# Relational graph layer on one core: H made beside relations 1 to 6 instead of 0 to 5

**Profile.** How to read it: one execution, slowest core, us unless ns; L and a number is a source line. 1 busy time by engine, 2 the same in 40 slices (tenths; PEclk the granted TensorE clock), 3 DMA queues, 4 the chain that set the end, 5 groups by cost and what they waited for, 6 DMA issues and landing times.

```text
span 442.0 us, 8122 instructions
## 1 busy us (share of the span) xinstructions
PE 433.3 (98%) x2294; PEld 218.3 (49%) x2294; DVE 266.6 (60%) x682; ACT 196.4 (44%) x421; POOL 153.7 (35%) x153
## 2 busy tenths in 40 slices
PE   8999999999999999999999999999999999999995
PEld 5445545555555454445544544544554454545444
DVE  4988889888989997245453335454444434443054
ACT  5477677776776563332233143133223213411333
POOL 5146676666762000342143035115205313420000
PEclk9999999999999999999999999999999999999999
DMA  7825232233123325113103201410420110192111
GB/s 276 298 56 115 95 122 37 108 98 120 46 101 103 118 46 141 30 41 122 35 16 108 56 15 39 125 30 23 125 41 18 39 30 15 39 129 48 31 45 72
DMA packets 37500, 34.80 MB, mean 79 GB/s; under 512 B 30319, under 2 KB 30700, under 8 KB 35422
## 3 DMA queue, kind: packets, MB, share of 16 engines
q1 hardware_dynamic: 32414, 29.62, 24.9%
q10 hardware_dynamic: 2592, 4.72, 3.7%
q0 software_dynamic: 2464, 0.11, 0.5%
HBM read 26.49 MB, written 1.38 MB: 63 GB/s over the span
## 4 chain that ended last, share of the span: by engine, by line
PE 88%; DVE 7%; issue 1%; DMA 1%; ACT 1%; SPq 1%; DVEq 0%; ACTq 0%
PE bank L981 42%; PE bank L1101 34%; PE bank L1128 5%; PE bank L1022 4%; PE bank L1045 2%; DVE oh L832 1%; DMA Hb<-in_xt_dram 1%; DVE oh L827 1%; DVE Hb L890 1%; PE bank L1053 1%; DVE whl L718 1%; SPq L308 0%; SPq L305 0%; DVE XT L705 0%; SPq L304 0%
## 5 line engine op out<-in xcount | busy, mean ns | idle before, releaser
L981 PE MATMUL bank<-whl,XT 128*128 128x512 f16 x960 | 224.4, 379 | 0.3 <-ACT bank L583 0.3
L1101 PE MATMUL bank<-Hb 128*128 (+1 forms) x700 | 161.8, 379 | 0.0
L981 PEld LDWEIGHTS bank<-whl,XT 128*128 128x128 f16 x960 | 91.6, 97 | 98.2 <-ACT bank L583 0.5
L1101 PEld LDWEIGHTS bank<-Hb 128*128 128x128 f16 x700 | 68.1, 98 | 74.2
L448 POOL DMA_INDIRECT table<-code_i,table_at x76 | 75.8, 997 | 44.1 <-issue 44.1
L827 DVE TENSOR_TENSOR oh<-iota,edges 128x768 f16<-128x768 f16 x40 | 38.2, 956 | 66.8 <-PE bank L1022 66.8
L414 POOL TENSOR_TENSOR Hb<-t,Hb 128x512 f32 x30 | 42.6, 1421 | 79.3 <-ACT Hb L560 79.3
L832 DVE TENSOR_SCALAR oh<-iota,edges 128x210 f16<-128x210 f16 x240 | 67.0, 348 | 0.0
L424 POOL TENSOR_TENSOR whl<-wf,whl 128x512 f16<-128x512 f32 x24 | 28.1, 1170 | 101.8 <-ACT whl L538 101.8
L560 ACT ACTIVATE Hb<-t 128x512 f32 x30 | 18.9, 630 | 93.7 <-DVE t L786 93.7
L786 DVE SCALAR_TENSOR_TENSOR t<-bias,bank 128x512 f32<-128x512 f32 x30 | 20.6, 686 | 61.0 <-PE bank L981 61.0
(11 more groups left out here) (93 smaller groups left out, 233.0 us busy)
## 6 DMA issues: line engine op xcount, KB each, us to landing
wf<-in_w_dram SPq DMA_DIRECT2D x16, 1024.0 KB
bias<-in_b_dram ACTq DMA_DIRECT2D x17, 256.0 KB, 3.2
table<-code_i,table_at POOLq DMA_INDIRECT x76
wf<-in_w_dram SPq DMA_DIRECT2D x2, 512.0 KB, 7.1
Hb<-in_x_dram SPq DMA_DIRECT2D x1, 1024.0 KB
out_dram<-Hb SPq DMA_DIRECT2D x4, 256.0 KB
Hb<-in_xt_dram SPq DMA_DIRECT2D x3, 320.0 KB, 5.3
wf<-in_w_self_dram SPq DMA_DIRECT2D x3, 256.0 KB, 5.6
```

The lines of the kernel that those rows point to most:

```text
L981: last = nc.tensor.matmul(dest[:, :], XT[:, k, xh, m * P:(m + 1) * P], whl[:, wslot, wh, k * D:(k + 1) * D], start=(k, xh, wh) == mm[0] an ...
L1101: last = nc.tensor.matmul(bank[nb][:, :], lhs[:, kb, nb * P:(nb + 1) * P], Hb[:, ds(slot + d, 1), kb, hl, :].rearrange("p a d -> p (a d)") ...
```

**Starting point.**

| what | value |
|---|---|
| time, median of 3 runs | 443.65 us (443.4 to 443.77) |
| the profiled execution: time, span | 444.05 us, 442.0 us |
| TensorE (PE) busy | 433.3 us, 98% |
| VectorE (DVE) busy | 266.6 us, 60% |
| ScalarE (ACT) busy | 196.4 us, 44% |
| GpSimd (POOL) busy | 153.7 us, 35% |
| chain of work that ended last | PE 88%, DVE 7% |

**Task.**

```python
h_self = x @ W_self.T + b_self
H_all = einsum('rod,nd->rno', W_rel, x) + b_rel[:, None, :]      # 16 x 625 x 512
agg = segment_sum(H_all[rel, tails], heads) + segment_sum(H_all[rel + R, heads], tails)
out = layernorm(x + relu(h_self + agg))
```

**Patch.** Six of the sixteen H were made beside relations 0 to 5, in the second half of each (steps 10, 12, 14, 16, 18 of 20). Now they are made beside relations 1 to 6, at steps 3, 7, 11, 15 and 19; the units stay at steps 1, 5, 9, 13 and 17. The loops over pairs of relations become a first relation, a loop of two pairs, and two relations behind it, and the load of x for the end is issued ahead of relation 6's transposes, on an earlier count. In the first seeded group ScalarE takes the row of room ahead of the bias load that waits for all of h_self. Ahead of the loop VectorE empties the first bank of h_self before it splits the last quarter of the first W.

```diff
--- before.py
+++ after.py
@@ -102,9 +102,9 @@
 
 
 
-A_SLOTS = [1, 5, 9, 13, 17]
-P2 = [("a", A_SLOTS.index(s)) if s in A_SLOTS else ("h", (s - 10) // 2) if s >= 10 and s % 2 == 0 else None
-      for s in range(20)]
+
+
+P2 = [(None, ("a", s // 4), None, ("h", s // 4))[s % 4] for s in range(20)]
 
 
 SORTED_AT = QUADS
@@ -341,27 +341,26 @@
                 load_w_early(W_SEEDED + 2)
                 transpose(rnd * UPR + NB - 1, NB - 1, 0)
 
-                def relation(k, par, load):
+                def relation(i, par, load=None):
+
                     for hb in range(NB):
-                        transpose(rnd * UPR + k * (2 * NB) + (par * NB + NB + hb), hb, 1 - par)
+                        transpose(rnd * UPR + i * NB + (NB + hb), hb, 1 - par)
                     if load:
-
-                        load_w((k * 2 + (SLOTS + 3 + par)) % SINGLES, 1 - par, w_lp,
-                               rnd * (W_POOL * KD) + (k * (2 * KD) + ((SLOTS + 1 + par - W_SEEDED) * KD + 1)))
-
-
+                        k, odd = load
+                        load_w((k * 2 + (SLOTS + 3 + odd)) % SINGLES, 1 - odd, w_lp,
+                               rnd * (W_POOL * KD) + (k * (2 * KD) + ((SLOTS + 1 + odd - W_SEEDED) * KD + 1)))
+
+                relation(0, 0)
                 with sp.Fori(0, 2) as k:
-                    relation(k, 0, True)
-                    relation(k, 1, True)
-                relation(2, 0, False)
-                relation(2, 1, False)
-
-
-                sp.wait_ge(h_mm, rnd * GPR + GPR + NB)
+                    relation(k * 2 + 1, 1, (k, 0))
+                    relation(k * 2 + 2, 0, (k, 1))
+                relation(R - 3, 1)
+
+                sp.wait_ge(h_mm, rnd * GPR + (SLOTS + R - 4) * NB + NB + 1)
                 sp.dma_start(xn[:, 0:NB - 1, :],
                              x[0:(NB - 1) * P, :].rearrange("(m p) d -> p m d", p=P)).then_inc(xn_in, 16)
                 sp.dma_start(xn[0:LASTP, NB - 1, :], x[(NB - 1) * P:N, :]).then_inc(xn_in, 16)
-                relation(3, 0, False)
+                relation(R - 2, 0)
                 for at, m, low, high in OUT_ROWS:
                     sp.wait_ge(o_done, rnd * NB + ENDS.index(m) + 1)
                     sp.dma_start(out[at:at + high - low, :], o[low:high, m, :]).then_inc(out_done, 16)
@@ -606,11 +605,12 @@
                 for n in range(SEEDED):
                     G, gg = n // (2 * NB), n % (2 * NB)
                     if n == 0:
+                        take_room(1)
                         load_bias(rnd, 1)
                     if n % NB == 2 and n // NB + 2 <= W_SEEDED:
                         load_bias(rnd, n // NB + 2)
                     w_high(rnd, G, gg, scaled=False, bias_k=None)
-                    if 2 * n + 1 < PAIRS:
+                    if 0 < 2 * n < PAIRS - 1:
                         take_room(2 * n + 1)
                     if n + SEED_LEAD < SEEDED:
                         seed(n + SEED_LEAD)
@@ -629,20 +629,24 @@
                 take_acc(rnd, NB - 1)
                 unit_out(rnd * UPR + NB - 1, NB - 1, 0)
 
-                def relation(i, k, par, with_h):
+                def relation(i, par, single=None):
+
                     for what, j in filter(None, P2):
                         if what == "a":
                             unit_out(rnd * UPR + (i + 1) * NB + j, j, 1 - par)
-                        elif with_h:
-                            gg = par * NB + j
+                        elif single:
+                            k, odd = single
+                            gg = odd * NB + j
                             w_scale(rnd, k + SLOTS // 2, gg)
                             w_high(rnd, k + SLOTS // 2, gg)
-                            high(rnd * GPR + k * (2 * NB) + SLOTS * NB + gg, k * 2 + par, gg, j)
-
-                with act.Fori(0, 3) as k:
-                    relation(k * 2, k, 0, True)
-                    relation(k * 2 + 1, k, 1, True)
-                relation(R - 2, 3, 0, False)
+                            high(rnd * GPR + k * (2 * NB) + SLOTS * NB + gg, k * 2 + odd, gg, j)
+
+                relation(0, 0)
+                with act.Fori(0, 2) as k:
+                    relation(k * 2 + 1, 1, (k, 0))
+                    relation(k * 2 + 2, 0, (k, 1))
+                relation(R - 3, 1, (2, 0))
+                relation(R - 2, 0, (2, 1))
 
 
                 act.wait_ge(xn_in, rnd * 32 + 32)
@@ -764,10 +768,11 @@
             dve.wait_ge(x_lo, 2 * KD)
             dve.sem_inc(w_lo, KD)
 
-            for k in range(KD):
+            for k in range(KD - 1):
                 split_w(0, 0, k)
             dve.wait_ge(bself_in, 16)
             take_self(0)
+            split_w(0, 0, KD - 1)
             dve.wait_ge(const_done, 5)
             first_hot(0)
             for m in range(1, NB):
@@ -901,22 +906,24 @@
                     if n == SORTED_AT - 1:
                         count_rounds(rnd)
 
-                def relation(i, k, par, with_h):
+                def relation(i, par, single=None, ahead=2):
 
                     u = (i + 1) * NB
                     up = (1 + par) % 2
                     for what, j in filter(None, P2):
                         if what == "a":
-                            if with_h or j + 2 < NB:
+                            if j + 2 < NB + ahead:
                                 one_hots(rnd * UPR + u + j + 2, u + j + 2, (up + j) % 2)
-                        elif with_h:
-                            gg = par * NB + j
-                            evacuate(rnd, k, gg, b_h2, SLOTS * NB)
-
-                with dve.Fori(0, 3) as k:
-                    relation(k * 2, k, 0, True)
-                    relation(k * 2 + 1, k, 1, True)
-                relation(R - 2, 3, 0, False)
+                        elif single:
+                            k, odd = single
+                            evacuate(rnd, k, odd * NB + j, b_h2, SLOTS * NB)
+
+                relation(0, 0)
+                with dve.Fori(0, 2) as k:
+                    relation(k * 2 + 1, 1, (k, 0))
+                    relation(k * 2 + 2, 0, (k, 1))
+                relation(R - 3, 1, (2, 0))
+                relation(R - 2, 0, (2, 1), ahead=0)
 
 
                 def fin(what, m):
@@ -1083,7 +1090,7 @@
                 pe.wait_ge(w_lo, rnd * (W_SEEDED * KD) + (W_SEEDED + 2) * KD)
                 gate(pe)
                 nc.disable_value_cache = False
-                def relation(i, k, slot, par, with_h):
+                def relation(i, slot, par, single=None, first=False, last_h=False):
                     up = (1 + par) % 2
                     pe.wait_ge(h_lo, rnd * GPR + (i * 2 + 1) * NB + 2)
                     for s in range(20):
@@ -1093,7 +1100,7 @@
                         d, nb = s // 10, s % 10 // 2
                         lhs = (AT, A)[d][par]
                         if d == 0 and s % 2 == 0:
-                            if par == 0 and with_h:
+                            if first:
                                 pe.wait_ge(acc_in, rnd * NB + nb + 1)
                             pe.wait_ge(t_in[nb], rnd * (R * 16) + i * 16 + 16)
                         for kb in ((0, 1, 2), (3, 4))[s % 2]:
@@ -1102,16 +1109,17 @@
                                     bank[nb][:, :], lhs[:, kb, nb * P:(nb + 1) * P],
                                     Hb[:, ds(slot + d, 1), kb, hl, :].rearrange("p a d -> p (a d)"),
                                     start=False, stop=False, skip_group_check=True)
-                        if not with_h and s == 10 + LAST * 2 + 1:
+                        if last_h and s == 10 + LAST * 2 + 1:
                             last.then_inc(half_mm, 1)
                         if what == "a":
                             unit_products(rnd * UPR + (i + 1) * NB + j, (up + j) % 2)
-                        if what == "h" and with_h:
+                        if what == "h" and single:
+                            k, odd = single
                             if j == 0:
-                                pe.wait_ge(w_lp, rnd * (W_POOL * KD) + k * (2 * KD) + (SLOTS + par - W_SEEDED) * KD + 1)
-
-                            pe.wait_ge(h_t, rnd * GPR + k * (2 * NB) + (SLOTS * NB + par * NB + j + NB))
-                            h_products(b_h2, j, par)
+                                pe.wait_ge(w_lp, rnd * (W_POOL * KD) + k * (2 * KD) + (SLOTS + odd - W_SEEDED) * KD + 1)
+
+                            pe.wait_ge(h_t, rnd * GPR + k * (2 * NB) + (SLOTS * NB + odd * NB + j + NB))
+                            h_products(b_h2, j, odd)
 
                 def last_relation(slot, par):
 
@@ -1139,10 +1147,12 @@
                     products(LAST, bank[LAST][:, 0:HALF], 0, HALF)
                     products(LAST, b_h2[:, 0:HALF], HALF, D)
 
-                with pe.Fori(0, 3) as k:
-                    relation(k * 2, k, k * 4, 0, True)
-                    relation(k * 2 + 1, k, (k * 4 + 2) % SLOTS, 1, True)
-                relation(R - 2, 3, 2, 0, False)
```

(6 more changed lines are left out.)

**Predicted.** The prediction took the kernel as bound by TensorE where the change acts, busy for 433 of 442 us. It summed 443.65 - 0.35 + 3.0 = 446.3 us, between 445.0 and 447.2, with slower at 88%.

**Outcome.** The kernel now needs 1.0% more time.

The changed kernel takes 448.02 us (447.75 to 449.14) against 443.71 us for the kernel before (the median of four executions, the profiled one among them), a ratio of 1.0102 with a 95% interval of 1.0083 to 1.012. It is slower, as forecast, but by 4.3 us where 2.7 were forecast, and outside the range.

The account below looks back on a forecast made before the run.

Parts of the forecast that it names:

- an idle stretch of about 3.0 us which nothing covers: Before the last relation: the last H group's way out through VectorE, ScalarE and GpSimd leaves TensorE idle, adding 3.0 us.
- spreading H has nothing to give: Relations with H: each follows the one before after 37.3 us without idle time, so moving H to 1 to 6 gains nothing.
- most of the early gain comes back one row later: At the start: TensorE waits for the second row of room instead, near 23.5 not 23.76 us; 0.35 us is kept.
- the two early waits: TensorE's start: waits for first row of room (1.0 us) and first seeded bank (0.3 us) lose their cause, 1.3 us.
- the x load is off the path: Load of x for the end: issued earlier, claimed off the path, with no term in the sum.

Follow-up runs that it names:

- the two small parts: Kernel before with only the row of room taken first and the first self bank emptied earlier, H beside relations 0 to 5: 443.47 us, ratio 0.9992.

**Why the prediction was wrong.**

**The main cause, outright.** The last group of H now ends right in front of the last relation, which waits for all of H. TensorE stands still for 2.9 us while VectorE, ScalarE and GpSimd bring that group out, and for most of the four microseconds behind that it runs at half its clock: the 120 matmuls of the last relation take 23.50 us instead of 21.65. Together that is 4.7 us; 0.5 us gained at the start leave 4.2 us of span. With the groups of H in relation 6 moved three steps forward, so that TensorE has 14 matmuls and a unit to do behind the last one, the kernel took 443.19 us, against 443.82 us for the kernel before on the same chip: no loss at all.

**The step that failed: an idle stretch was priced at its length.** The sum was 443.65 - 0.35 + 3.0 us, the last term for "an idle stretch of about 3.0 us which nothing covers". The term was right as far as it went (2.87 us in the trace), but what the stretch does to TensorE's clock stood in no term, so it was put at nothing. The windows behind the wait show 0.51 and 0.63 of the full clock, 6 and 7 matmuls in 2 us instead of 10 or 11, and 1.85 us lost while the engine counts as fully busy. Adding that one term to the sum, 446.3 + 1.85, gives 448.15 us against 448.02 measured. Two runs show that the idle causes it. With 13 matmuls put into the stretch, whose result nobody reads, everything else being as in the changed kernel, the clock stayed at 1.00, the last relation took 21.82 us and the kernel 446.35 us, close to the 446.3 us that the prediction had named. With an idle stretch of 3.9 us put into the kernel before, H left where it was, the last relation took 23.51 us.

**It could have been seen ahead.** The profile before shows the granted clock at 9 tenths or more in every slice, and TensorE had never stood still for long: from its first matmul on, its longest waits were two of 1.0 us. Behind one of them, which lies ahead of the first unit of relation 0 and ends at 169.43 us, the clock was 1.00 (a row of its waits, and the window behind it):

```profile
PE bank L1022 <- ACT Hb L568: 1.0, 1, 1.0
...
170.00:180.00 10.00, 10.00 (x56) 5.14 (x54) 4.17 (x15) 1.78 (x5) 0.00 (x0) 1.00 0.30 58
```

A stretch three times as long was outside what that trace had tried. The Trainium skill says, on the page "TensorE: Matmul & The Clock Gate", section "HAM oscillation — how this bites in real kernels", that a long enough wait of the engine throttles it, so that the work behind the wait starts cold, at the lower clock. The trace agrees in that (0.51 behind the wait), but the 2.9 us that were enough here are less than the bound that this section of the Trainium skill gives, and the measurement decides.

**Right: spreading H has nothing to give.** The prediction held that the relations with H follow each other without idle time, so that another order gains nothing. From the first unit of relation 0 to the last relation both kernels take 245.3 us, and the wait of 1.0 us ahead of that unit is in both. Without a wait ahead of the last relation, the kernel with H in relations 1 to 6 and the kernel before with only the two small parts took 443.19 and 443.47 us.

**Right: most of the early gain comes back one row later.** It was held that 0.35 of the two early waits' 1.3 us would stay. The wait for the first row of room went, but one of 0.8 us for the second row took its place, because ScalarE's bias load still waits for all of h_self in front of it. What stayed is some 0.5 us, a little more than held: the end of relation 0's first unit comes at 169.34 to 169.86 us in the four traces with the new start and at 169.92 to 170.15 us in the three with the old one. (The wait itself is no measure of it: it is 0.3 to 1.0 us in the four and 0.5 to 1.0 in the three.) With these two parts alone the kernel took 443.47 us against 443.82, a ratio of 0.9992 with an interval of 0.9983 to 1.0002, so by the time alone it isn't shown there. In the kernel with H in relations 1 to 6 and no wait ahead of the last relation it is: 443.19 us, a ratio of 0.9983 with an interval of 0.9973 to 0.9992.

**Right: the x load is off the path.** It is issued earlier (at 374.94 us instead of 390.28), and no wait of TensorE's names it.

**What to carry to other kernels.**

Before work is moved to the end of a stage, look at what the next stage waits for first: a result that was needed a whole stage later and is now needed at once shows its full way through the engines, here 2.9 us, and a few steps of other work behind it hide that for nothing. When a change opens an idle stretch on TensorE longer than any in the trace, price the matmuls behind it at the lower clock too (1.85 us here); the busy share won't show it, the granted clock in the windows and the spacing of the matmuls will. Where such a stretch can't be avoided, matmuls for nothing can keep the clock, but they give back only the clock's part (1.7 of 4.3 us here), while another order gave back all.

**What the runs showed of the hardware.**

- An idle stretch of TensorE of 2.9 us, after 400 us at a granted clock of 1.00, was followed by matmuls at a granted clock near half (0.51 in one stretch of 2 us, 0.63 in the next, where it rose) and a loss of 1.85 us. In the trace with 3.9 us of idle the loss was the same, 1.86 us (23.51 against 21.65); the three other executions of that kernel had spans longer by 0.8 to 1.3 us and have no trace.
- The clock need not fall with the end of the idle stretch: with 3.9 us of idle the last relation's first 0.88 us ran at 1.00, and only then came 0.52.
- Near this length it isn't certain: with 2.7 us of idle the trace shows 1.00 behind the wait and a span of 444.8 us, and of the three other executions of the same kernel one had 444.4 us (mean clock 1.000) and two had 446.0 and 447.1 us (0.995 and 0.996), without a trace. With 2.9 us the mean clock was 0.995 or 0.996 in all four. So a trace without a loss doesn't show that the next execution has none.
- 13 matmuls of 512 columns whose result nobody reads, 2.81 us in place of the idle stretch, left the granted clock at 1.00.
